# Loading item 0's q, k and mask rows in the projection phase, in buffers shared with the mix, and the shift rows' transfers ahead of the v rows

## The chip, the cores and the metric

The kernel runs on one core of one Trainium2 chip. The metric is the device time of one execution in microseconds (us). The core has five engines that work side by side and meet only at semaphores: TensorE (PE, with its weight loads shown apart as PEld), VectorE (DVE), ScalarE (ACT), GpSimd (POOL) and SyncE (SP). Nearly all DMAs of the stretches told of here are issued by SP, in the order in which they stand in SP's program; they are carried out by 16 DMA engines.

## The reference

Four sequences of 1024 tokens with 512 channels go through an attention layer and a mixture of low-rank experts, each with layer norms and a residual. The change touches the hand-over from the first part of the attention layer to the second.

```python
x = x + layernorm(attn(layernorm(x)))          # 16 heads of 32 channels
x = x + layernorm(ffn(layernorm(x)))           # routed low-rank experts

def attn(x):
    q, k, v = x @ w_q.T, x @ w_k.T, x @ w_v.T  # then split into heads
    q, k = rope(q), rope(k)
    scores = q @ k.T / sqrt(32)
    scores = where(mask, scores, -inf)         # causal in blocks of 64 tokens
    return (softmax(scores) @ v) @ w_o.T
```

## The kernel before

The kernel is written by hand as four phases, each with its own block of instructions for every engine. A block ends only when all engines, SP with its waits for outstanding stores among them, have come to its end; then the next block begins on all of them.

**Projection** (`project_phase`, L111). The 4096 rows are taken in 8 groups (g) of 512. A group has 4 pairs (p), each one a 256-column chunk of q or k, then 4 tiles of v. PE projects a pair (L420), DVE and POOL rotate it (L354, L232), ACT and DVE split it into a high and a low fp32r part (L283, L351), and SP stores the four 256 KB pieces into `qk_cols` in HBM (`store_qk`, L180). `qk_sb` has two buffers, so ACT's split of pair q (L277) waits until the store of pair q-2 has landed. v tiles go to `v_rows` (L189). The normalised, transposed rows `xnT` have two buffers, one for even groups and one for odd. At its end SP waits until every store of q, k and v has landed (L218 to L221).

**Attention** (`attention_phase`, L453). There are 16 items: one sequence and 4 of its heads each. An item needs `qT` and `kT`, 128 partitions wide: three times 32 rows of q or k (high and low parts, one head's 128 KB in six transfers, `load_head`, L562), and from row 96 on 32 mask rows, which come from a small table that ACT rounds to fp32r (L652) and SP copies to all four heads (`spread_aux`, L592). `qT` and `kT` have two buffers, for even and odd items. An item has 48 chunks c:

- a first pass, PE L767 and DVE L689, whose row maxima give shifts; when 16 of its chunks are done (g = 0) and when all 48 are (g = 1), DVE writes the shifts (L691 to L708), PE turns them (L774), ACT stages them (`take_shift`, L658) and SP copies them into two rows of `qT` (`spread`, L583);
- a second pass, PE L784, which needs the shift rows of g = 0 from c = 0 and those of g = 1 from c = 16 on (L781); ACT takes the exponential (L669), POOL writes the low half of it for two chunks at a time (L644), and PE multiplies both halves with v (L798, L800) ten chunks later.

The first pass of item i+1 is interleaved with the second pass of item i. Only item 0's first pass stands alone at the head of the phase (L806). At that point SP issues the mask table, head 0 of item 0, the mask copies, heads 1 to 3, v of item 0, the mask copies of the other buffer, all heads of item 1 (behind waits for the first pass, L565), v of item 1 and then the shift rows. In each later item SP's order (L610 to L634) is: head 3 and v of item i+1, where v waits for the last use of its buffer (L576), then the shift rows of g = 1 of item i, then a store, then the shift rows of g = 0 of item i+1.

**Mix and experts** follow. `EarlyMix` (L1279) holds their first buffers (`w`, `raw`, `ctx_z`, `ctx_y`, `x_in`); they are filled from item 14 on. Before the change they are allocated after the projection and unused until then.

## Time and profile before

| | us |
|---|---|
| median of 3 runs | 2186.4 (2184.26 to 2186.86) |
| the profiled execution, its own time | 2185.56 |
| its span in the profile | 2183.4 |
| projection, to the first instruction of the attention phase | 327.2 |
| attention, item 0's first pass alone | 327.2 to 372.14 |
| attention, the 16 items' second passes | 372.14 to about 948 |
| mix and experts | from about 948 |

TensorE is busy for 2042.5 us of the span (94%), DVE 1529.1 (70%), ACT 1127.7 (52%) and POOL 932.4 (43%), but these are averages over four phases with different limits. The page's line of 40 slices shows two places where PE is far below nine tenths for a slice: the seventh (327 to 382 us), which also has a lower granted clock, and the end of the attention phase. How to read the rows further on: "idle before" in brackets is the time that the engine did nothing just ahead of an instruction, with what released it; a time such as 34.25 for x24 is the length of a run of 24 like instructions; "SPq" is the issuing of a DMA, not its transfer.

### The profile page before, as it was taken

Reading aid. Unit: us, or ns where it says so; the run is one execution under the profiler, and the core shown is the slowest. Engines: PE = TensorE matmul, PEld = TensorE weight load, DVE = VectorE, ACT = ScalarE, POOL = GpSimd, SP = SyncE. Lnnn points to the kernel's source line nnn. Section 1 sums busy time; section 2 is a strip of 40 time slices with the busy share of each in tenths; the row PEclk is TensorE's granted clock in tenths of the full one; section 3 lists DMA queues with packets and bytes.
Section 4 is the critical chain, followed back from the end, with each engine's and each line's share of the span. In section 5 each row is a group of like instructions: output and inputs, shape, how many; then the busy total and the mean of one; then the engine's idle time right before and its main releaser. Section 6 shows DMA issues by size and latency. Waiting matters only on the chain. (4 is left out here: it accounts for less than half of the span.)

```text
span 2183.4 us, 40671 instructions
## 1 busy us (share of the span) xinstructions
PE 2042.5 (94%) x14952; PEld 1722.6 (79%) x14952; DVE 1529.1 (70%) x3465; ACT 1127.7 (52%) x2301; POOL 932.4 (43%) x1099
## 2 busy tenths in 40 slices
PE   6999976999999999879996999999999999999997
PEld 5777764777777777668886899899988899889996
DVE  6676655989888888837884666666666666666665
ACT  4434331666666666646664444444444444444443
POOL 3545531999999999878770000000000000000001
PEclk9999995999999999989996999999999999999999
DMA  6555457444454545148875101111111101111101
GB/s 209 186 171 196 144 176 189 118 132 131 120 132 119 136 115 161 39 150 301 301 270 181 44 20 54 59 54 59 54 54 59 58 20 54 54 59 58 54 20 34
DMA packets 145398, 248.21 MB, mean 114 GB/s; under 512 B 18224, under 2 KB 70512, under 8 KB 145072
## 3 DMA queue, kind: packets, MB, share of 16 engines
q1 hardware_dynamic: 135984, 220.45, 33.9%
q10 hardware_dynamic: 9216, 25.17, 3.0%
q8 instruction: 118, 1.93, 0.4%
q14 instruction: 80, 0.66, 0.1%
HBM read 146.31 MB, written 96.63 MB: 111 GB/s over the span
## 5 line engine op out<-in xcount | busy, mean ns | idle before, releaser
L644 POOL TENSOR_TENSOR b_p_lo<-b_prob 128x896 f16<-128x896 f32 (+2 forms) x384 | 548.9, 1470 | 77.2 <-ACT b_prob L669 77.1
L669 ACT ACTIVATE b_prob<-b_ps_second 128x512 f32<-128x512 f32 (+3 forms) x768 | 364.2, 490 | 181.7 <-PE b_ps_second L784 159.5
L1518 ACT ACTIVATE k_raw<-e_ps_h,k_b_sb 128x256 f32<-128x256 f32 x512 | 240.5, 470 | 420.3 <-PE e_ps_h L1647 420.3
L1635 PEld LDWEIGHTS e_ps_h<-k_w,f_w 128*128 128x128 f32 x3072 | 399.9, 189 | 28.2 <-issue 4.8
L1635 PE MATMUL e_ps_h<-k_w,f_w 128*128 128x256 f32 x3072 | 406.1, 281 | 5.0 <-PEq L34 4.4
L1668 PE MATMUL e_ps_y<-f_w,e_h_hi 128*128 128x512 f32 x1024 | 363.5, 395 | 0.0
L784 PE MATMUL b_ps_second<-b_qT,b_kT 128*128 128x512 f32 (+3 forms) x768 | 328.4, 429 | 18.6 <-DMA b_qT<-b_stage 17.3
L1568 DVE TENSOR_TENSOR k_raw<-k_raw,k_x_in 128x256 f32<-128x256 f32 x256 | 107.8, 421 | 304.5 <-ACT k_raw L1518 304.5
L689 DVE TENSOR_REDUCE b_pmax<-b_ps_first 128x1 f32<-128x512 f32 (+3 forms) x512 | 289.7, 587 | 39.1 <-PE b_ps_first L767 33.8
L1527 ACT ACTIVATE e_h_hi<-k_raw 128x256 fp32r<-128x256 f32 (+1 forms) x512 | 266.5, 521 | 84.6 <-DVE k_raw L1570 84.6
L95 POOL TENSOR_TENSOR e_coef<-e_mean_var,k_norm_consts 128x1 f32<-128x1 f32 x32 | 8.7, 273 | 705.7 <-DVE e_mean_var L1605 705.7
L767 PE MATMUL b_ps_first<-b_kT,b_qT 112*128 112x512 f32 (+3 forms) x768 | 273.3, 366 | 27.4 <-DMA b_kT<-b_aux_r 21.0
L798 PE MATMUL b_ps_ctx<-b_v,b_prob 128*128 128x97 bf16 x2304 | 285.1, 214 | 9.1 <-DVE b_ctx_sb L726 5.4
L798 PEld LDWEIGHTS b_ps_ctx<-b_v,b_prob 128*128 128x128 bf16 x2304 | 183.9, 98 | 131.9 <-issue 72.8
L800 PE MATMUL b_ps_ctx<-b_v,b_p_lo 128*128 128x65 bf16 x2304 | 265.3, 195 | 0.0
L1668 PEld LDWEIGHTS e_ps_y<-f_w,e_h_hi 128*128 128x128 f32 x1024 | 192.9, 188 | 46.0
L1668 PE MATMUL e_ps_y<-f_w,e_h_lo 128*128 128x512 f32 x512 | 202.6, 396 | 0.0
L1576 DVE TENSOR_TENSOR e_h_lo<-k_raw,e_h_hi 128x512 fp32r<-128x512 f32 x256 | 177.2, 692 | 25.6 <-ACT e_h_hi L1527 0.9
L800 PEld LDWEIGHTS b_ps_ctx<-b_v,b_p_lo 128*128 128x128 f16 x2304 | 194.2, 100 | 0.0
L420 PE MATMUL a_ps_qk<-a_xnT,a_w 128*128 128x512 f32 x768 | 183.2, 396 | 1.7 <-DVE a_xnT L340 1.7
L767 PEld LDWEIGHTS b_ps_first<-b_kT,b_qT 112*128 112x128 f32 x768 | 153.0, 202 | 35.4 <-issue 21.4
L784 PEld LDWEIGHTS b_ps_second<-b_qT,b_kT 128*128 128x128 f32 x768 | 147.1, 192 | 28.8 <-DMA b_qT<-b_stage 18.8
(155 smaller groups left out, 3492.8 us busy)
## 6 DMA issues: line engine op xcount, KB each, us to landing
qk_cols<-a_qk_sb SPq DMA_DIRECT2D x128, 256.0 KB
b_qT<-qk_cols SPq DMA_DIRECT2D x192, 128.0 KB, 3.0
b_kT<-qk_cols SPq DMA_DIRECT2D x192, 128.0 KB, 3.3
xnT_tiles<-c_xnT ACTq DMA_DIRECT2D x32, 512.0 KB, 4.2
k_w<-xnT_tiles SPq DMA_DIRECT2D x16, 1024.0 KB, 5.1
v_rows<-a_v_sb SPq DMA_DIRECT2D x32, 388.0 KB, 5.8
b_v<-v_rows SPq DMA_DIRECT2D x16, 776.0 KB, 4.6
a_x_sb<-x SPq DMA_DIRECT2D x16, 512.0 KB, 5.7
```

The source lines that it names most:

```text
L420: last = nc.tensor.matmul(ps_qk[:, u, b], w[:, w_, p, c, b * P:(b + 1) * P], xnT[:, g % 2, x_, c], start=k == 0, stop=k == 3 * CT - 1)
L644: nc.gpsimd.tensor_tensor(p_lo[:, r, :w], prob[:, r, :w], high_half(r)[:, :w], ALU.subtract).then_inc(lo_ready, 1)
L669: nc.scalar.activation(prob[:, r, cols], ps_second[:, n % SB, :width(n)], ACT.Exp, scale=SCALE).then_inc(exp_ready, 1)
L689: nc.vector.tensor_reduce(out, ps_first[:, slot(FIRST, f), :w], AX_X, ALU.max, negate=True).then_inc(first_read, 1)
L767: nc.tensor.matmul(ps_first[:, slot(FIRST, f), :w], qT[0:MROW, u, h, t * P:(t + 1) * P], kT[0:MROW, u, h, k0:k0 + w], start=True, stop=Tru ...
L784: nc.tensor.matmul(ps_second[:, n % SB, :w], kT[0:KQ, u, h, kt * P:(kt + 1) * P], qT[0:KQ, u, h, g * G + t0 * P:(g + 1) * G], start=True, ...
L798: nc.tensor.matmul(ps_ctx[:, m % 2, t * VW:(t + 1) * VW], high_half(r)[:, cols], v3[:, u, kt, h], start=kt == 0 and t == 0, stop=False, sk ...
L800: last = nc.tensor.matmul(ps_ctx[:, m % 2, t * VW:t * VW + 1 + 2 * D], p_lo[:, r, cols], v3[:, u, kt, h, 0:1 + 2 * D], start=False, stop=F ...
L1518: nc.scalar.activation(h[:, f % 2, k], ps_h[:, bank(t, f), 0:G], ACT.Gelu_apprx_tanh, bias=b1_sb[:, f:f + 1]).then_inc((h0_ready, h1_ready ...
L1527: nc.scalar.activation(h_hi[:, b, slots], h[:, b, slots], ACT.Copy).then_inc(hi_ready, 1)
L1635: nc.tensor.matmul(ps_h[:, b, 0:G], wts.w1[:, w_, c, cols], xT[:, u, :, x_, c], start=first, stop=False, skip_group_check=True)
L1668: last = nc.tensor.matmul(ps_y[:, t.u, j], (h_hi, h_lo)[x_][:, b, 2, rows], wts.w2[:, w_, f], start=f == 0 and q == 0, stop=False, skip_gr ...
```

## The change

Item 0's `qT` and `kT` are filled during the projection. The `qT` buffer for even items becomes the memory of `early.w`, which is also the projection's `xnT` buffer for even groups; the `kT` buffer for even items is a new tensor that lives through both phases. Six transfers of 512 KB (32 rows, 4 heads each) replace the 24 of 128 KB: three for `kT` in group 5, three for `qT` in group 7, after the last even group's v is projected. The mask table is loaded in group 1, rounded by ACT in group 2, and copied into `kT` in group 6 and into `qT` in group 7. To make room, the projection's raw weights, one of its `xn`, `xnT` and `qk_sb` buffers are laid into the buffers of `EarlyMix`, which is now allocated first.

In the attention phase SP begins with v of item 0, copies the mask rows for odd items from those of even items, and issues all heads of item 1 without waits. PE waits for one count of the eight transfers instead of one per head. In every item from 1 on the shift rows of g = 1 are issued before v of the next item instead of after it.

```diff
@@ project_phase
-        w_raw = s.sb("w_raw", [P, NW, CT, CHUNK])
+        w_own = s.sb("w_raw", [P, 3, CT, CHUNK])
+        w_raw = [part.rearrange("p (c o) -> p c o", o=CHUNK) for part in (early.raw[:, 0], early.raw[:, 1], early.x_in[:].rearrange("p u o -> p (u o)"))]
+        w_raw += [w_own[:, k] for k in range(3)]
+        n_aux = aux_q.shape[0]
+        aux_raw = w_own[0:n_aux, 0:2].rearrange("p k c o -> p k (c o)")
+        aux_r = early.raw[0:n_aux].bitcast(F32R)
...
-        xnT = s.sb("xnT", [P, 2, 2, CT, G], F32R)
+        xnT = (early.w, s.sb("xnT", [P, 2, CT, G], F32R))
...
+            def load_item0(j, r, part):
+                for u in range(2):
+                    sp.wait_ge(qk_stored[u], 64 * (PAIRS * T // G // 2))
+                if j == 0:
+                    sp.wait_ge(v_projected, GT * (NG - 1))
+                sp.dma_start(item0.rows[j][r * D:(r + 1) * D].bitcast(F32),
+                             qk_cols[j, part, 0:item0.HI * D, 0:T].rearrange("(h d) t -> d h t", d=D)).then_inc(item0.loaded, 16)
+
+            def spread_aux(j):
+                sp.wait_ge(aux_ready, 1)
+                sp.dma_start(item0.rows[j][3 * D:3 * D + n_aux].bitcast(F32),
+                             aux_r[:, j].bitcast(F32).unsqueeze(1).broadcast_to([n_aux, item0.HI, T])).then_inc(item0.loaded, 16)
...
                         store_qk(q - 1)
                     elif g > 0:
                         store_v(GT * g - 1)
+                    if g == 1 and p == 0:
+                        sp.wait_ge(w_lo_ready, NW)
+                        sp.dma_start(aux_raw[:, 0], aux_q).then_inc(aux_loaded, 16)
+                        sp.dma_start(aux_raw[:, 1], aux_k).then_inc(aux_loaded, 16)
+                    if g == NG - 3 and p > 0:
+                        load_item0(1, p - 1, (0, 1, 0)[p - 1])
+                    if g == NG - 1 and p < 3:
+                        load_item0(0, p, (0, 0, 1)[p])
+                    if g in (NG - 2, NG - 1) and p == 3:
+                        spread_aux(NG - 1 - g)
@@ project_phase, ACT
+                    if g == 2 and p == 0:
+                        act.wait_ge(aux_loaded, 32)
+                        nc.scalar.activation(aux_r, aux_raw, ACT.Copy).then_inc(aux_ready, 1)
@@ attention_phase
-        qT = s.sb("qT", [P, 2, HI, T], F32R)
-        kT = s.sb("kT", [P, 2, HI, T], F32R)
+        qT = (item0.rows[0], s.sb("qT", [P, HI, T], F32R)[:])
+        kT = (item0.rows[1], s.sb("kT", [P, HI, T], F32R)[:])
@@ attention_phase, SP
-                if i == 1:
-                    sp.wait_ge(first_done, GT * h + 1)
-                elif i >= 2:
+                if i >= 2:
...
-            load_head(0, 0)
-            sp.wait_ge(aux_ready, 1)
-            spread_aux(0)
-            for h in range(1, HI):
-                load_head(0, h)
             load_v(0)
-            spread_aux(1)
+            for rows in (qT, kT):
+                sp.dma_start(rows[1][AUX:AUX + n_aux].bitcast(F32),
+                             rows[0][AUX:AUX + n_aux, 0:1].bitcast(F32).broadcast_to([n_aux, HI, T])).then_inc(aux_spread, 16)
             for h in range(HI):
                 load_head(1, h)
             load_v(1)
+            sp.wait_ge(aux_spread, 32)
             spread(0, 0)
             spread(0, 1)
...
                 if 1 <= i < ITEMS - 1:
                     load_head(i + 1, HI - 1)
+                if i >= 1:
+                    spread(i, 1)
+                if 1 <= i < ITEMS - 1:
                     load_v(i + 1)
                 if i >= 1:
-                    spread(i, 1)
                     store(i - 1, 1)
@@ attention_phase, PE
-                if g == 0 and t == 0:
-                    pe.wait_ge(qk_loaded[h], 96 * (i + 1))
+                if g == 0 and t == 0 and i >= 1:
+                    pe.wait_ge(qk_loaded[h], 96 * i)
...
-            pe.wait_ge(aux_spread[0], 32)
+            pe.wait_ge(item0.loaded, 16 * 8)
@@ build_program
-        project_phase(nc, consts, t["x"], ...)
         early = EarlyMix(k, C, t["w_ra"].shape[1])
+        with Space(nc, "j_") as j:
+            item0 = FirstItem(j, early, t["cos_cols"].shape[1])
+            project_phase(nc, consts, early, item0, t["x"], ...)
+            attention_phase(nc, consts, early, item0, ...)
         head = ExpertHead(k, early, xnT_tiles, zm_tiles, w_rows, t["b1_cols"])
```

## Rows read from the trace of the kernel before

**Rows 1.** PE's waits over the whole run: us in total, times, longest

```profile
PE b_ps_first L767 <- DMA b_kT<-b_aux_r: 21.0, 1, 21.0
PE b_ps_second L784 <- DMA b_qT<-b_stage: 17.3, 15, 1.4
...
PE b_ps_first L767 <- DMA b_kT<-qk_cols: 6.0, 4, 2.6
```

**Rows 2.** Timeline of the hand-over: start, us, engine, line, count, idle before

```profile
327.20 0.35 SPq L559 DMA_DIRECT2D b_aux_raw<-aux_q  x1
...
327.49 0.31 ACT L649 ACTIVATE b_identity_r<-k_identity 128x128 fp32r<-128x128 f32 x1 [6.93 <-PEq L34]
...
330.23 1.91 ACT L652 ACTIVATE b_aux_r<-b_aux_raw 32x2048 fp32r<-32x2048 f32 x1 [2.43 <-DMA b_aux_raw<-aux_k]
...
339.49 1.51 PE L767 MATMUL b_ps_first<-b_kT,b_qT 112*128 112x128 f32 x4 [20.97 <-DMA b_kT<-b_aux_r]
...
340.05 1.74 DVE L689 TENSOR_REDUCE b_negmax<-b_ps_first 128x1 f32<-128x128 f32 x4 [11.66 <-PE b_ps_first L767]
...
343.56 1.55 PE L767 MATMUL b_ps_first<-b_kT,b_qT 112*128 112x128 f32 x4 [2.56 <-DMA b_kT<-qk_cols]
...
350.35 1.81 DVE L689 TENSOR_REDUCE b_negmax<-b_ps_first 128x1 f32<-128x128 f32 x4 [1.35 <-PE b_ps_first L767]
...
354.55 15.22 DVE L689 TENSOR_REDUCE b_pmax<-b_ps_first 128x1 f32<-128x512 f32 x30 [0.95 <-PE b_ps_first L767]
...
372.14 0.77 PE L784 MATMUL b_ps_second<-b_qT,b_kT 128*128 128x512 f32 x1 [0.33 <-DMA b_qT<-b_stage]
```

**Rows 3.** Stretches of the hand-over: PE, PEld, DVE, ACT, POOL busy (instructions), clock, DMA share, GB/s

```profile
318.50:339.50 21.00, 0.03 (x2) 0.04 (x1) 1.60 (x2) 3.47 (x4) 1.85 (x2) 0.58 0.76 216
...
353.80:368.50 14.70, 14.25 (x31) 8.30 (x30) 13.95 (x28) 0.59 (x1) 0.00 (x0) 0.50 1.04 246
372.00:380.00 8.00, 7.86 (x28) 6.34 (x29) 4.62 (x11) 5.22 (x12) 5.57 (x5) 0.50 0.02 4
```

**Rows 4.** The same columns, for stretches chosen by what the DMA engines carry

```profile
297.00:302.00 5.00, 5.00 (x24) 4.14 (x23) 2.73 (x5) 1.27 (x2) 2.54 (x2) 1.00 0.53 187
...
333.00:338.00 5.00, 0.00 (x0) 0.00 (x0) 0.00 (x0) 0.00 (x0) 0.00 (x0) 0.50 0.91 184
338.00:346.00 8.00, 3.06 (x8) 1.86 (x8) 3.51 (x8) 0.00 (x0) 0.00 (x0) 0.50 1.00 249
...
296.00:319.00 23.00, 21.38 (x94) 17.05 (x92) 13.59 (x20) 7.65 (x13) 10.81 (x9) 1.00 0.51 161
...
328.50:371.00 42.50, 22.16 (x54) 13.90 (x54) 24.36 (x55) 2.50 (x2) 0.00 (x0) 0.50 0.99 240
```

**Rows 5.** DMA issues, 405 to 420 us: count, KB each, us to landing

```profile
b_kT<-qk_cols SPq DMA_DIRECT2D x3, 128.0 KB, 2.9
```

**Rows 6.** Timeline of item 1, SP's issues, ACT's staging and PE at c = 16

```profile
407.45 1.35 SPq L570 DMA_DIRECT2D b_kT<-qk_cols  x3
413.46 0.38 SPq L577 DMA_DIRECT2D b_v<-v_rows  x1
413.88 2.41 SPq L583 DMA_DIRECT2D b_qT<-b_stage  x4
...
409.40 0.59 ACT L658 ACTIVATE b_stage<-b_ps_first 8x512 fp32r<-8x512 f32 x1 [0.41 <-PE b_ps_first L774]
...
418.61 0.51 PE L784 MATMUL b_ps_second<-b_qT,b_kT 128*128 128x512 f32 x1 [1.10 <-DMA b_qT<-b_stage]
```

**Rows 7.** POOL's timeline in the attention phase, three of its runs

```profile
420.55 34.24 POOL L644 TENSOR_TENSOR b_p_lo<-b_prob 128x1024 f16<-128x1024 f32 x24 [1.11 <-ACT b_prob L669]
...
562.92 1.89 POOL L644 TENSOR_TENSOR b_p_lo<-b_prob 128x1024 f16<-128x1024 f32 x1 [1.93 <-ACT b_prob L669]
...
883.52 33.46 POOL L644 TENSOR_TENSOR b_p_lo<-b_prob 128x1024 f16<-128x1024 f32 x23 [1.53 <-ACT b_prob L669]
```

**Rows 8.** Stretch of one whole item, the columns of Rows 3

```profile
406.50:441.85 35.35, 34.25 (x397) 25.87 (x394) 31.45 (x80) 23.83 (x50) 34.24 (x25) 1.00 0.48 129
```

More of the change, by code:

```diff
@@ L108, in make_identity, with project_phase @@
                             base=0, pattern=[[-1, P]], channel_multiplier=1).then_inc(made, 1)
-def project_phase(nc, consts, x, w_qkv, cos_cols, sin_cols, qk_cols, v_rows):
+def project_phase(nc, consts, early, item0, x, w_qkv, cos_cols, sin_cols, aux_q, aux_k, qk_cols, v_rows):
     N, C = x.shape
@@ L134, in project_phase @@
         coef = s.sb("coef", [P, XB, 4])
-        xn = s.sb("xn", [P, 2, C])
-        xnT = s.sb("xnT", [P, 2, 2, CT, G], F32R)
+        xn = (early.ctx_y, s.sb("xn", [P, C]))
+        xnT = (early.w, s.sb("xnT", [P, 2, CT, G], F32R))
         turned = s.sb("turned", [P, 2, 4, G])
         rot = s.sb("rot", [P, 2, 2, G])
-        qk_sb = s.sb("qk_sb", [P, 2, 2, 2, G], F32R)
+        qk_own = s.sb("qk_sb", [P, 3, 2, G], F32R)
+        qk_sb = ((early.ctx_z[:], qk_own[:, 0]), (qk_own[:, 1], qk_own[:, 2]))
         v_rest = s.sb("v_rest", [P, 2, C])
@@ L160, in project_phase @@
         v_stored = s.sems("v_stored", VB)
+        aux_loaded, aux_ready = s.sem("aux_loaded"), s.sem("aux_ready")
         waited = consts.waited
@@ L186, in store_qk @@
                         rows = qk_cols[p // 2, part].rearrange(QK_ROWS, g=2, h=H // 2, b=2)[p % 2, b]
-                        sp.dma_start(rows[:, :, cols], qk_sb[:, u, part, b].bitcast(F32)).then_inc(qk_stored[u], 16)
+                        sp.dma_start(rows[:, :, cols], qk_sb[u][part][:, b].bitcast(F32)).then_inc(qk_stored[u], 16)
             def store_v(m):
@@ L262, in normalise @@
                     act.wait_ge(xT_in_psum, m - 1)
-                nc.scalar.activation(xn[:, m % 2], x_sb[:, m % XB], ACT.Identity, bias=coef[:, m % XB, 3:4],
+                nc.scalar.activation(xn[m % 2][:], x_sb[:, m % XB], ACT.Identity, bias=coef[:, m % XB, 3:4],
                                      scale=coef[:, m % XB, 2:3]).then_inc(xn_ready, 1)
@@ L270, in take_hi @@
                     act.wait_ge(v_projected, GT * (g - 1))
-                nc.scalar.activation(xnT[:, g % 2, 0, :, i * P:(i + 1) * P], ps_xT[:, m % 2], ACT.Copy).then_inc(xT_hi_ready, 1)
+                nc.scalar.activation(xnT[g % 2][:, 0, :, i * P:(i + 1) * P], ps_xT[:, m % 2], ACT.Copy).then_inc(xT_hi_ready, 1)
             def weights_hi(k):
                 act.wait_ge(w_loaded[k], 16)
-                nc.scalar.activation(w[:, 0, k], w_raw[:, k], ACT.Copy).then_inc(w_hi_ready, 1)
+                nc.scalar.activation(w[:, 0, k], w_raw[k], ACT.Copy).then_inc(w_hi_ready, 1)
             def pair_hi(q):
@@ L282, in pair_hi @@
                     act.wait_ge(rotated, 2 * q + b + 1)
-                    nc.scalar.activation(qk_sb[:, u, 0, b], rot[:, u, b], ACT.Copy).then_inc(qk_hi_ready, 1)
+                    nc.scalar.activation(qk_sb[u][0][:, b], rot[:, u, b], ACT.Copy).then_inc(qk_hi_ready, 1)
             def first_part(m):
@@ L406, in transpose @@
                 for c in range(CT):
-                    last = nc.tensor.transpose(ps_xT[:, m % 2, c], xn[:, m % 2, c * P:(c + 1) * P], identity[:])
+                    last = nc.tensor.transpose(ps_xT[:, m % 2, c], xn[m % 2][:, c * P:(c + 1) * P], identity[:])
                 last.then_inc(xT_in_psum, 1)
@@ L419, in project_qk @@
                         for x_, w_ in SPLIT_PAIRS:
-                            last = nc.tensor.matmul(ps_qk[:, u, b], w[:, w_, p, c, b * P:(b + 1) * P], xnT[:, g % 2, x_, c],
+                            last = nc.tensor.matmul(ps_qk[:, u, b], w[:, w_, p, c, b * P:(b + 1) * P], xnT[g % 2][:, x_, c],
                                                     start=k == 0, stop=k == 3 * CT - 1)
@@ L434, in project_v @@
                     for x_, w_ in SPLIT_PAIRS:
-                        last = nc.tensor.matmul(ps_v[:, u].rearrange("p (k o) -> p k o", o=CHUNK), xnT[:, g % 2, x_, c, rows],
+                        last = nc.tensor.matmul(ps_v[:, u].rearrange("p (k o) -> p k o", o=CHUNK), xnT[g % 2][:, x_, c, rows],
                                                 w[:, w_, 4:6, c], start=k == 0, stop=k == 3 * CT - 1)
@@ L450, in _, with attention_phase @@
                     project_v(GT * g + i)
-def attention_phase(nc, consts, early, qk_cols, v_rows, aux_q, aux_k, ctx_rows, x, w_o, w_ra, w1, w2):
+def attention_phase(nc, consts, early, item0, qk_cols, v_rows, aux_q, ctx_rows, x, w_o, w_ra, w1, w2):
     C, N = qk_cols.shape[2:]
@@ L649, in _ @@
             nc.scalar.activation(identity_r[:], identity[:], ACT.Copy).then_inc(id_r_made, 1)
-            act.wait_ge(aux_loaded, 32)
-            n_aux = aux_q.shape[0]
-            nc.scalar.activation(aux_r[0:n_aux], aux_raw[0:n_aux], ACT.Copy).then_inc(aux_ready, 1)
             def take_shift(i, g):
@@ L783, in second_pass @@
                     pe.wait_ge(exp_ready, n - SB + 1)
-                nc.tensor.matmul(ps_second[:, n % SB, :w], kT[0:KQ, u, h, kt * P:(kt + 1) * P],
-                                 qT[0:KQ, u, h, g * G + t0 * P:(g + 1) * G], start=True, stop=True).then_inc(second_done, 1)
+                nc.tensor.matmul(ps_second[:, n % SB, :w], kT[u][0:KQ, h, kt * P:(kt + 1) * P],
+                                 qT[u][0:KQ, h, g * G + t0 * P:(g + 1) * G], start=True, stop=True).then_inc(second_done, 1)
             def with_v(n):
@@ L810, in _ @@
             shift(0, 1)
-            pe.wait_ge(aux_spread[1], 32)
+            pe.wait_ge(aux_spread, 32)
             for n in range(NC * ITEMS + LAG):
@@ L1321, in piece, with __init__ @@
         return src, lambda wts, part: wts.w2[:, part, rows].rearrange("p t o -> p (t o)")
+class FirstItem:
+    HI = 4
+    def __init__(self, s, early, T):
+        qT = early.w[:].rearrange("p a c o -> p (a c o)").rearrange("p (h t) -> p h t", t=T)
+        self.rows, self.loaded = (qT, s.sb("kT0", [P, self.HI, T], F32R)[:]), s.sem("item0_loaded")
 class ExpertHead:
```

30 lines of the change are left out of this document (11 added, 19 removed).

## The prediction

> **What bounds the kernel now.** I read four views in this order. First PE's waits over the whole run: three of them belong to the attention phase's inputs, 21.0 us for item 0's mask rows, 6.0 us for item 0's heads, and 17.3 us in 15 waits of at most 1.4 us for shift rows [rows 1]. They are the only large PE waits that the diff touches, and they lie in two places with different limits, so I took each place by itself.
>
> The first is the hand-over. Its timeline shows the attention block opening at 327.20, but PE's first product of item 0 only at 339.49; then PE does four products per head and waits again for the next head (2.56 us the first time), until DVE ends the fourth head's reduces at 350.35 + 1.81 = 352.16 [rows 2]. Over the 21 us from 318.5 to 339.5 PE did 0.03 us of work [rows 3]. From 354.55 DVE reduces without a gap (30 in 15.22 us) [rows 2]; there DVE is the bound, busy 13.95 of 14.70 us [rows 3]. All this time the DMA engines are full, share 0.99 at 240 GB/s from 328.5 to 371.0 [rows 4], and the second pass starts at 372.14, 0.33 us after PE was ready, released by the shift rows at the end of that stream [rows 2].
>
> The second place is the steady state. In one item of 35.35 us PE is busy 34.25 and POOL 34.24 [rows 8]. POOL's timeline shows the same from its side: runs of 24 instructions, one item's worth, in 34.24 us without a gap, and then a gap of 1.11 us [rows 7]. The gap stands where PE waited 1.10 us at c = 16 for the g = 1 shift rows [rows 6]. There are 15 such runs from 420.55 to 883.52, over items 1 to 14 (item 5 has two), and their gaps sum to 18.7 us [rows 7]. So PE and POOL are level, and each item stops both once.
>
> **Part 1: item 0 loaded early.** Gone from the attention phase: the mask table's loads, ACT's rounding of 1.91 us, 24 head transfers and two mask copies, with every PE wait for them. What is then late at the start is ACT's copy of the identity, done at 327.49 + 0.31 = 327.80 [rows 2]; I let PE start at 327.9. DVE follows PE by 340.05 - 339.49 = 0.56 us; sixteen reduces at 1.81 us per four are 7.24 us [rows 2]; so they end at 335.70 instead of 352.16. From there to the second pass the chain is unchanged (shift, 32 reduces, shift): 372.14 - 352.16 = 19.98 us, less the 0.33 us wait, 19.65. The second pass would start at 355.35, **16.8 us earlier**, 28.15 us after the block opens. I keep the granted clock at 0.50 there, as it was during the reduces and for the first 8 us of the second pass [rows 3]; the reduces set the pace, so the clock is no term.
>
> Does the DMA stream still end before that? It now carries item 1 (24 x 128 KB), two mask copies of 512 KB and two v of 776 KB: 5648 KB, 5.78 MB. At 240 GB/s that is 24.1 us. It begins 1.3 us after the opening, as before, and the release came 372.14 - 371.00 = 1.1 us after its end [rows 2, 4]: 26.5 us after the opening, 1.6 us ahead of PE. At the 184 GB/s of the stretch with the mask copies [rows 4] it would be 31.4 + 2.4 = 33.8 us, 5.7 us late; I take the mean of the like stream, no cost, and keep 5.7 for the range. The waits of PE on the odd items' mask rows, and of SP ahead of the shift rows on the same two copies, come after much of this stream has been issued; they are covered by it.
>
> What is added to the projection: two table loads and ACT's 1.91 us; ACT is busy 7.65 of 23 us in the last group [rows 4], so it is hidden. Eight transfers of 512 KB (0.524 MB): six loads at 249 GB/s are 2.1 us each, two copies at 184 x 1/0.91 = 202 GB/s are 2.6 us each [rows 4]. SP issues each in about 0.6 us (four in 2.41 [rows 6]); queued behind it is the next pair's store. The four in groups 5 and 6 have the v tiles' time to be made up for, and I cost them at nothing; without that cover, ACT's split of a later pair would wait for its buffer. The first of group 7's four meets a queue that is nearly empty between two groups. The other three, 2.1 + 2.1 + 2.6 = 6.8 us, lie in the last 23 us, ahead of stores for which the block waits. There the DMA share stays at 0.53 with 187 GB/s in mid-store, while 338 to 346 shows 1.00 with 249 [rows 4]. Half the DMA time is free, which reads as no cost if the free half takes the transfers; if each store keeps to its own half of the engines and the transfers are spread over all, they queue up on that half. I take the second, because the share does not rise while stores follow one another; the free time on the busy half is then 23 x (1 - 161/187) = 3.2 us [rows 4], so the block **opens 6.8 - 3.2 = 3.6 us later** (ends 0 and 6.8). The Trainium skill (DMA: Bandwidth & Descriptors, section Why a DMA increments its semaphore by 16 and not by 1) says that a transfer is split over the largest number of engines up to 16 that divides the slowest dimension of both sides, and takes the lowest-numbered ones. The stores' slowest dimension is 8 heads, the loads' 32 rows; by that rule stores sit on the same 8 engines and loads on all 16, the share of 0.53 agrees, the free half is no help, and the 3.6 us stand rather than none.
>
> Part 1: 16.8 - 3.6 = **13.2 us** (9.0 to 16.8, or 4.3 with the slow stream as well).
>
> **Part 2: shift rows ahead of v.** In item 1, ACT had staged the shift rows at 409.40 + 0.59 = 409.99, but SP sat at the v issue until 413.46 and issued the four copies from 413.88 to 416.29; PE was released at 418.61, 2.3 us after the last issue [rows 6]. With the new order SP is free from 407.45 + 1.35 = 408.80, so the copies are issued from 410.0 to 412.4. Ahead of them in the DMA queue is only head 3 (landed 2.9 us after its issue [rows 5], 411.7). They land at 412.4 + 2.3 = 414.7; PE needs them at 418.61 - 1.10 = 417.5. v is issued when its buffer comes free, as before, and the store behind it no later. The whole wait goes: 17.3 less the 0.33 counted in part 1, **17.0 us**. Next late are PE and POOL themselves at 34.25 us per item [rows 8]. Bounds: POOL's gaps cap it at 18.7; if a wait for POOL, DVE or the staging comes in its place, it could be nothing. Near the cap, since both engines lose the same 1.1 us at the same point [rows 6, 7].
>
> **Sum.** 13.2 + 17.0 = 30.2 us off the profiled execution's own 2185.56 (2.2 over its span) gives 2155.4; the median of the runs lies 0.8 higher, so 2156.2, in round terms **2156 us**.
>
> **Rivals.**
> 1. *The last stores end much later.* All 6.8 us lie on the block's opening and ACT's last split is held up too; part 1 falls to about 9: 2160. For it: the stores run with few gaps. Against it: the gaps of 3.2 us. 0.12.
> 2. *The shift rows of item 0 land late*, behind item 1's heads: half of the 5.7 us: 2159. For it: a slack of only 1.6 us in the sum. 0.10.
> 3. *A new wait in the steady state.* PE and POOL are within 0.01 us of each other per item, with DVE at 31.45 behind them [rows 8]; without the pause that let the slower one catch up, each stands for the other's jitter, and half of part 2 is lost: 2165. Against it: POOL's runs had no gap within an item [rows 7]. 0.12.
> 4. *Part 2 does not do what it says*: the copies still land after c = 16, behind head 3's transfers: 2156 + 17 = 2173. Against it: 2.8 us of room. 0.03.
> 5. *Slower.* The transfers into 32 rows by 4 heads run on few DMA engines, and the last stores wait behind them on these. Group 7's four take 3 x 2.1 + 2.6 = 8.9 us at 16 engines; at k engines 8.9 x 16/k. Both gains without the drain are 33.8 us, so it decides at about 4 engines (35.6 - 3.2 = 32.4) and loses below; at 2 it costs 71.2 - 3.2 = 68 us: 2220. Against it: the mask copies, of the same shape, ran at a share of 0.91 [rows 4]. 0.03.
> 6. *The clock returns during the reduces*, since PE no longer stops between heads; the first 8 us of the second pass, at 0.50 with POOL busy 5.57 [rows 3], could give back up to 2 us: 2154. 0.05.
>
> **How the numbers follow.** The forecast has 0.55 for itself, with 2152 to 2160 by its bounds. To leave out no more than 2 in 10 the range takes in rivals 1, 2, 3 and 6: **2150 to 2167**. A measurement of this kernel can tell about 0.2% (4.4 us) from no change. Faster than that: all but rival 5 and what I have not thought of, 0.94; within it 0.02; slower 0.04.
>
> **What would show it.** Right: the attention block opens between 329 and 332; PE's first product comes under 1 us later, with no DMA waits between heads; the second pass starts 28 us after the opening; POOL runs without gaps at c = 16 and items take about 34.3 us; PE's wait for shift rows falls from 17.3 us to under 1. Wrong: an opening after 335 (rival 1 or 5); a wait of the first second-pass product on the shift rows (rival 2); items still above 35 us, with the wait under another name (rival 3) or the old one (4).

## The result and the profile after

The changed kernel takes 2148.2 us (median of 4 runs, 2146.28 to 2150.74), the kernel before 2186.6 us beside it: a ratio of 0.9827 (0.981 to 0.9844), or 38.5 us gained. The forecast was 30.2 us and 2156 us, with a range from 2150 to 2167; the time lies 2 us below that range. The profiled execution of the changed kernel took 2149.0 us, its span is 2146.8 us.

The places that the forecast names look like this afterwards. First PE's waits from 340 to 915 us, which is the attention phase behind item 0's sixteen narrow reduces (us in total, times, longest):

```profile
PE b_ps_ctx L816 <- DVE b_ctx_sb L744: 6.2, 1, 6.2
PE b_ps_ctx L816 <- POOL b_p_lo L665: 5.0, 8, 1.5
PE b_ps_first L792 <- DVE b_shiftc L726: 2.2, 1, 2.2
PE b_ps_second L802 <- ACT b_prob L687: 0.5, 3, 0.2
```

The three waits of [rows 1] are gone, the 17.3 us for shift rows among them. The largest one left, 6.2 us for DVE, happens once, in the last item; it comes back below.

The timeline of the hand-over, to be laid beside [rows 2]:

```profile
330.46 0.31 ACT L670 ACTIVATE b_identity_r<-k_identity 128x128 fp32r<-128x128 f32 x1 [10.59 <-PEq L34]
330.71 0.38 SPq L603 DMA_DIRECT2D b_v<-v_rows  x1
...
330.82 7.10 PE L785 MATMUL b_ps_first<-j_kT,k_w 112*128 112x128 f32 x18 [13.00 <-ACT b_identity_r L670]
331.67 6.46 DVE L707 TENSOR_REDUCE b_negmax<-b_ps_first 128x1 f32<-128x128 f32 x16
...
340.52 15.23 DVE L707 TENSOR_REDUCE b_pmax<-b_ps_first 128x1 f32<-128x512 f32 x30 [0.94 <-PE b_ps_first L785]
...
357.59 0.73 PE L802 MATMUL b_ps_second<-k_w,j_kT 128*128 128x512 f32 x1
```

The block opens at 330.46 instead of 327.20. PE then has its first product after 0.36 us, all sixteen reduces run as one row, and the second pass starts 27.1 us after the opening with no DMA in its bracket: at 357.59 instead of 372.14, which is 14.55 us earlier.

POOL's timeline through the phase, to be laid beside [rows 7]:

```profile
370.58 513.08 POOL L665 TENSOR_TENSOR b_p_lo<-b_prob 128x1024 f16<-128x1024 f32 x359 [0.41 <-ACT b_prob L687]
885.85 0.83 POOL L665 TENSOR_TENSOR b_p_lo<-b_prob 128x384 f16<-128x384 f32 x1 [2.18 <-ACT b_prob L687]
888.19 25.23 POOL L665 TENSOR_TENSOR b_p_lo<-b_prob 128x1024 f16<-128x1024 f32 x16 [1.52 <-ACT b_prob L687]
```

Where there were 15 runs with gaps of 18.7 us in sum, there is one run of 359 instructions without a gap. It ends in the last item, with two gaps (2.18 and 1.52 us). And one whole item, in the columns of [rows 3], to be laid beside [rows 8]:

```profile
391.90:426.02 34.12, 34.12 (x397) 25.80 (x395) 31.06 (x80) 23.87 (x50) 34.12 (x25) 1.00 0.49 134
```

PE and POOL are both busy for the whole stretch: 34.12 us instead of 35.35.

In that item, SP, ACT and PE at c = 16 stand as follows, to be laid beside [rows 6]:

```profile
395.42 2.42 SPq L609 DMA_DIRECT2D b_qT<-b_stage  x4
398.87 0.38 SPq L603 DMA_DIRECT2D b_v<-v_rows  x1
...
394.81 0.59 ACT L676 ACTIVATE b_stage<-b_ps_first 8x512 fp32r<-8x512 f32 x1 [0.41 <-PE b_ps_first L792]
...
402.75 0.48 PE L802 MATMUL b_ps_second<-b_qT,b_kT 128*128 128x512 f32 x1
```

ACT has staged the rows at 395.40 and SP issues their transfers 0.02 us later, 4.9 us ahead of PE's use from the last issue's end; the v issue has moved behind them.

From the two profiled executions the whole difference of spans, 36.6 us, can be put together:

| part of the span | before | after | gained |
|---|---|---|---|
| start to the second pass of item 0 | 372.14 | 357.59 | 14.55 |
| from there to POOL's last instruction | 575.72 | 555.83 | 19.89 |
| mix phase | 219.93 | 220.64 | -0.71 |
| experts | 1006.68 | 1003.80 | 2.88 |

What the four rows leave out of the spans, 8.9 us, is the same before and after.

### The profile page after: what moved, and what is told of

It reads as the page before. It is cut to its first block and busy times, and to the rows that moved or that the text cites. A ratio compares the mean times of both kernels' runs of the same rounds, so it can differ in the third digit from the quotient of the medians.

```text
span 2146.8 us, 40657 instructions
## 1 busy us (share of the span) xinstructions
PE 2033.9 (95%) x14952; PEld 1716.1 (80%) x14952; DVE 1522.8 (71%) x3465; ACT 1130.1 (53%) x2301; POOL 934.8 (44%) x1099
## 5 line engine op out<-in xcount | busy, mean ns | idle before, releaser
L802 PE MATMUL b_ps_second<-b_qT,b_kT 128*128 128x512 f32 (+3 forms) x384 | 164.1, 428 | 0.9 <-ACT b_prob L687 0.5
L802 PE MATMUL b_ps_second<-k_w,j_kT 128*128 128x512 f32 (+3 forms) x384 | 163.7, 428 | 0.0
L785 PE MATMUL b_ps_first<-j_kT,k_w 112*128 112x512 f32 (+3 forms) x384 | 138.0, 379 | 13.4 <-ACT b_identity_r L670 13.0
L1527 POOL TENSOR_TENSOR k_raw<-k_raw,k_ctx_y 128x512 f32<-128x512 f32 x32 | 41.3, 1290 | 242.0 <-ACT k_ctx_y L1572 240.4
L785 PE MATMUL b_ps_first<-b_kT,b_qT 112*128 112x512 f32 (+3 forms) x384 | 134.9, 352 | 0.0
```

Source lines behind the costliest of these rows:

```text
L785: nc.tensor.matmul(ps_first[:, slot(FIRST, f), :w], qT[u][0:MROW, h, t * P:(t + 1) * P], kT[u][0:MROW, h, k0:k0 + w], start=True, stop=Tru ...
L802: nc.tensor.matmul(ps_second[:, n % SB, :w], kT[u][0:KQ, h, kt * P:(kt + 1) * P], qT[u][0:KQ, h, g * G + t0 * P:(g + 1) * G], start=True, ...
```

## The experiments

The theory is the one of the prediction: two gains that add up, one in the hand-over (smaller by what three transfers cost that stand among the last stores) and one in the items (POOL's gaps). The open questions were whether the two are independent, what sets the block's opening, what bounds the items now, and where the 2.9 us in the experts come from.

**Part 1 alone: the old order of shift rows and v.**

```
                 if 1 <= i < ITEMS - 1:
                     load_head(i + 1, HI - 1)
-                if i >= 1:
-                    spread(i, 1)
                 if 1 <= i < ITEMS - 1:
                     load_v(i + 1)
                 if i >= 1:
+                    spread(i, 1)
                     store(i - 1, 1)
```

> Part 1 alone: the changed kernel with the old order in the attention phase (v rows ahead of the g = 1 shift rows). Theory (two gains with nothing in common, 14.5 us at the hand-over and about 19.8 in the items, the rest of the difference of the two profiles chance in the mix and the experts): the second pass starts near 357.6 us, POOL has a gap of about 1.2 us at c = 16 in each of items 1 to 14, 18 to 19 us in all, and the time is about 2172 us. Rival (the new places of the buffers also make the later phases faster): 2168 to 2170 us, with the mix and experts 2 to 4 us shorter than in the kernel before.

2170.7 us, ratio 0.9928 (0.9909 to 0.9946): 15.6 us off. The block opens at 331.03 and the second pass starts at 358.17. PE's waits for shift rows are back (PE's waits from 300 to 955 us), and POOL's runs of 24 with them (three rows of its timeline):

```profile
PE b_ps_second L801 <- DMA b_qT<-b_stage: 8.5, 7, 1.6
PE b_ps_second L801 <- DMA k_w<-b_stage: 8.1, 7, 1.3
```

```profile
406.20 34.26 POOL L664 TENSOR_TENSOR b_p_lo<-b_prob 128x1024 f16<-128x1024 f32 x24 [1.27 <-ACT b_prob L686]
441.61 34.26 POOL L664 TENSOR_TENSOR b_p_lo<-b_prob 128x1024 f16<-128x1024 f32 x24 [1.15 <-ACT b_prob L686]
476.94 34.27 POOL L664 TENSOR_TENSOR b_p_lo<-b_prob 128x1024 f16<-128x1024 f32 x24 [1.07 <-ACT b_prob L686]
```

The gaps of items 1 to 14 sum to 18.7 us again, as in the kernel before. The time lies between what the theory and the rival expect; which of them is right on the experts is settled by the second profile of the kernel before, further down.

**Part 2 alone: the kernel before with shift rows ahead of v.** The two lines `if i >= 1:` and `spread(i, 1)` are moved ahead of `load_v(i + 1)` in the kernel before; nothing else.

> Part 2 alone: the kernel before with only the shift rows issued ahead of the v rows. Theory: the second pass starts at 372 us as before, POOL runs without gaps from item 1 to item 14, all 18.7 us of its gaps go (not the 17.0 forecast), about 1 us more in item 15, and the time is 2167 us. Rival (a wait for POOL or DVE takes part of its place, and the changed kernel owes the rest to part 1): 2170 to 2175 us, with gaps of POOL or waits of PE on DVE left in the items.

2163.0 us, ratio 0.9901 (0.9881 to 0.9921): 23.3 us off, an interval from 17 to 26. The second pass starts at 372.26, as in the kernel before, behind the same wait for the mask rows (21.0 us). POOL then runs through:

```profile
384.51 476.76 POOL L646 TENSOR_TENSOR b_p_lo<-b_prob 128x1024 f16<-128x1024 f32 x334 [0.36 <-ACT b_prob L671]
862.47 2.47 POOL L646 TENSOR_TENSOR b_p_lo<-b_prob 128x896 f16<-128x896 f32 x2 [1.21 <-ACT b_prob L671]
866.76 33.48 POOL L646 TENSOR_TENSOR b_p_lo<-b_prob 128x1024 f16<-128x1024 f32 x23 [1.82 <-ACT b_prob L671]
```

Only two gaps are left in items 1 to 14, 3.0 us together, and they are not of the shift rows. PE waits once for a head of item 15:

```profile
861.11 0.33 PE L769 MATMUL b_ps_first<-b_kT,b_qT 112*128 112x128 f32 x1 [3.22 <-DMA b_kT<-qk_cols]
```

From 862.2, 1.1 us after this wait, the granted clock is at its lower level (1.2 GHz) for 3.4 us. The profiled execution took 2167.56 us, 4.5 more than the median. So each part does its own work: 15.6 + 23.3 = 38.9 us alone, 38.5 together, where each of these figures is known to within some 4 us.

**The changed kernel again**, unedited, for a second profile.

> The changed kernel once more, to see what of its time is chance. Theory: the attention phase opens within 0.5 us of 330.5, the second pass starts within 0.5 us of 357.6, POOL's run without gaps has the same length within 1 us; what differs from the first profile lies in the mix and the experts, 2 us either way; 2146 to 2151 us. Rival (the 2.9 us of the experts are part of the change): their length stays at 1003.8 within 0.5 us and the time at 2148 within 1 us.

2149.4 us, ratio 0.9832 (0.9809 to 0.9854). The block opens at 333.52, 3.1 us later than in the first profile, and the second pass starts 27.1 us after that again, at 360.66. The 0.5 us that the expectation allowed is missed by far: the same program can differ by 3 us in when its last store has landed. The span is 2147.3 us all the same: the mix takes 218.4 us here and not 220.6.

**All four transfers of the last group at its start.**

```
-                    if g == NG - 1 and p < 3:
-                        load_item0(0, p, (0, 0, 1)[p])
-                    if g in (NG - 2, NG - 1) and p == 3:
-                        spread_aux(NG - 1 - g)
+                    if g == NG - 1 and p == 0:
+                        for r in range(3):
+                            load_item0(0, r, (0, 0, 1)[r])
+                        spread_aux(0)
+                    if g == NG - 2 and p == 3:
+                        spread_aux(1)
```

> The changed kernel with all three q transfers and the mask copy of group 7 issued at its first pair, where the DMA engines are idle for some 3 us, instead of one behind each pair's stores. Theory (the last stores queue behind them on the same DMA engines): the attention phase opens 2 to 3 us earlier, at 327.5 to 328.5 us, the second pass at about 355, and the time is 2 to 3 us under the changed kernel's of this call. Rival (the last stores end later for another reason, or the early queue holds up the first pair's store instead): it opens within 0.5 us of 330.5.

2148.4 us, ratio 0.9829 (0.9807 to 0.9851), so no change, and the opening is at 330.79, as the rival has it. Putting the transfers ahead does not bring the end forward: the stores behind them wait, and ACT waits for a store before it can refill its buffer (ACT's timeline):

```profile
309.90 1.15 ACT L315 ACTIVATE k_ctx_z<-a_rot 128x512 fp32r<-128x512 f32 x2 [9.94 <-DMA qk_cols<-a_qk_sb]
```

**Three transfers fewer.**

```
-                    if g == NG - 1 and p < 3:
-                        load_item0(0, p, (0, 0, 1)[p])
-                    if g in (NG - 2, NG - 1) and p == 3:
-                        spread_aux(NG - 1 - g)
+                    if g == NG - 1 and p == 0:
+                        load_item0(0, 0, 0)
+                    if g == NG - 2 and p == 3:
+                        spread_aux(1)
...
-            pe.wait_ge(item0.loaded, 16 * 8)
+            pe.wait_ge(item0.loaded, 16 * 5)
```

> The changed kernel without three of the eight transfers of 32 rows that now stand among the stores: two of item 0's q transfers and the mask's copy of the projection's last group are left out, so item 0's output is of other data. Theory (these transfers run on the stores' own engines, work-conserving, and the block ends when the last store has landed): they took about 2.1, 2.1 and 2.6 us on those engines, shared with the stores, so the attention block opens 3 to 6 us earlier than in the changed kernel, at 326.3 to 327.5 us, and the second pass begins near 354. Rival (the later opening comes from the shared buffers, from SP's time to issue, or from the other transfers): the block still opens at 330 or later. The rest of the items runs as in the changed kernel, without gaps on POOL.

2138.2 us in one run. The block opens at 325.18:

```profile
325.18 0.31 ACT L670 ACTIVATE b_identity_r<-k_identity 128x128 fp32r<-128x128 f32 x1 [6.49 <-PEq L34]
```

That is earlier than either theory or rival had it, and as early as in the kernel before, which opened at 327.20, 326.34 and 325.77 in the profiles of its old hand-over. The five kernels with all eight transfers in place (the changed kernel twice, part 1 alone, the loads first, and the one with less POOL work below) open at 330.46, 333.52, 331.03, 330.79 and 331.32, 331.4 on average. The three transfers thus cost 6.2 us by this average (5.3 against the first profile), of the 6.8 us that they would need by themselves. Of the 3.2 us that the prediction took off for free time among the stores, 0.6 to 1.5 are there. This price rests on one profile with fewer transfers, and one program's opening can differ by 3 us; the opening is still earlier than all five. The rival (buffers, issue time) falls. Of the 10 us by which this kernel is faster, 5.3 are the earlier opening; 3.8 are between the start of the second pass and POOL's end (551.99 instead of 555.83 us), where the gaps in the last item are missing; the rest is in the phases behind.

**The same three transfers in pieces of 8 rows.** Each of the two q transfers and the mask's copy becomes four transfers, with the same bytes.

```
+            def load_item0_in_four(r, part):
+                for a in range(0, D, 8):
+                    sp.dma_start(item0.rows[0][r * D + a:r * D + a + 8].bitcast(F32),
+                                 qk_cols[0, part, 0:item0.HI * D, 0:T].rearrange("(h d) t -> d h t", d=D)[a:a + 8]).then_inc(item0.loaded, 16)
...
-                        load_item0(0, p, (0, 0, 1)[p])
+                        load_item0_in_four(p, (0, 0, 1)[p])
```

> The changed kernel with those three transfers (two of q, the mask's copy) each cut into four of 8 rows, same bytes, same packets of 4 KB. The Trainium skill (DMA: Bandwidth & Descriptors, section Why a DMA increments its semaphore by 16 and not by 1) would put a transfer whose slowest dimension has 8 rows on 8 engines. Theory (what counts is the load of the engines on which the stores run): if 8 rows land on those same engines, they have another 6.8 us of work, and the block opens at 337 to 340 us; ScalarE may wait for a store before it can refill a buffer. Rival (what counts is the bytes in flight as a whole): the bytes are the same and the block opens within 2 us of the changed kernel's 330.5 to 333.5.

2149.2 us in one run; the block opens at 332.98, inside the span of the five openings above, not at 337 to 340. The theory behind the expectation falls, as far as one run can tell. The stretch from 308 to 320 us in four kernels (the columns of [rows 3]): before, changed, three transfers fewer, pieces of 8 rows:

```profile
308.00:320.00 12.00, 9.38 (x41) 7.11 (x39) 6.83 (x11) 5.36 (x10) 5.96 (x5) 1.00 0.51 155
```

```profile
308.00:320.00 12.00, 8.68 (x37) 6.52 (x36) 6.12 (x9) 5.93 (x10) 6.00 (x6) 1.00 0.72 200
```

```profile
308.00:320.00 12.00, 7.50 (x32) 5.55 (x30) 4.95 (x7) 5.31 (x9) 7.08 (x6) 1.00 0.61 202
```

```profile
308.00:320.00 12.00, 9.01 (x33) 6.83 (x31) 4.03 (x7) 3.94 (x7) 6.00 (x5) 0.86 0.52 196
```

With pieces of 8 rows the DMA share is 0.52, as with stores alone (0.51), and with transfers of 32 rows it is 0.72; yet the bytes per second are the same, 196 and 200 GB/s. A larger share moved no more, and a smaller one moved no less. The Trainium skill (DMA: Bandwidth & Descriptors, section Why a DMA increments its semaphore by 16 and not by 1) would put pieces of 8 rows on 8 engines; the share of 0.52 agrees with it. The trace does not name the engines that carried a packet. That is a rule on where a transfer runs, and the price did not follow from it. ACT had to wait 4.8 us for a store here, which the changed kernel's first profile does not have and its second has with 2.3 us. What sets the 200 GB/s was not tried.

**Less work on POOL.** Its last instruction of each item does 128 columns in place of 384, so a part of the low half of the probabilities is left out.

```
                 r, w = n // 2 % (RP // 2), width(n) + width(n + 1)
+                if n % NC == NC - 2:
+                    w = P
```

> The changed kernel with POOL's last instruction of each item at 128 columns in place of 384 (a part of the low half of the probabilities is left out), some 0.55 us less POOL work per item. Theory (PE and POOL are each within 0.2 us of the period, so neither alone sets it): PE's period of an item stays near 34.07 us, POOL shows gaps of about 0.4 us per item, and the last item's POOL work ends only about 2 us earlier than in the changed kernel. Rival (POOL alone sets the period): the period falls by the 0.55 us to 33.5 or 33.6 us, and the attention phase ends about 8 us earlier, so the time falls by 0.4%.

2149.6 us (2147.93 to 2152.35), no change. One item, as above, and two rows of POOL's timeline:

```profile
406.00:440.06 34.06, 34.06 (x394) 25.79 (x393) 31.06 (x80) 23.82 (x51) 33.82 (x25) 1.00 0.49 134
```

```profile
371.00 33.82 POOL L667 TENSOR_TENSOR b_p_lo<-b_prob 128x1024 f16<-128x1024 f32 x24 [0.41 <-ACT b_prob L689]
405.06 33.82 POOL L667 TENSOR_TENSOR b_p_lo<-b_prob 128x1024 f16<-128x1024 f32 x24 [0.24 <-ACT b_prob L689]
```

POOL is 0.43 us shorter per item and idles 0.24 us, and PE is still busy throughout, at 34.06 us. From the opening to POOL's end it takes 580.6 us instead of the 583.0 and 581.9 of the changed kernel's two profiles, 1.4 to 2.4 us less, close to the 2 us expected. So in this kernel PE sets the item, and POOL waits for it. In the changed kernel neither waits for the other from item 1 to item 14: PE takes 34.1 us per item there, from 391.90 to 869.02 in 14 items, and POOL 34.2, so POOL falls behind PE by some 0.15 us in each, from 3.2 to 5.2 us, and it is POOL that ends the phase. No wait for shift rows is left that an order of transfers could take away; a wait for a head of item 15, 0.5 us, is left in this profile, as is one of 3.2 us in that of part 2 alone.

**The kernel before again**, for a second profile.

> The kernel before again, for a second profile. Theory (that its experts took 1006.68 us and the changed kernel's 1003.80 is chance, as the order of work there is the same): the experts take anything from 1003.5 to 1006.7 us, and the attention block opens at 326 to 328 us with POOL's gaps of items 1 to 14 adding up to 17 to 20 us. Rival (the change altered the experts): 1006.7 us again.

2184.2 us in one run. The experts, in the first and second profile of the kernel before and in the changed kernel (the columns of [rows 3]):

```profile
1174.71:2181.39 1006.68, 988.90 (x6240) 889.31 (x6240) 644.54 (x1461) 482.88 (x1063) 81.08 (x160) 0.99 0.16 50
```

```profile
1176.47:2180.01 1003.54, 985.00 (x6240) 885.17 (x6240) 644.89 (x1461) 483.44 (x1063) 81.38 (x160) 0.99 0.17 50
```

```profile
1140.98:2144.78 1003.80, 986.65 (x6240) 886.67 (x6240) 644.85 (x1461) 484.07 (x1063) 81.35 (x160) 0.99 0.17 50
```

The unchanged code takes 1006.68 us once and 1003.54 us the next time. The 2.9 us of the table are no effect of the change: from the first to the last instruction on the experts' own tiles it is 1003.4 us in the first profile of the kernel before, and 1000.0 to 1001.3 in the other ten, of old and new kernels alike. In this profile the attention block opens at 325.77, and the second pass starts at 372.41 all the same; POOL's gaps in items 1 to 14 sum to 23.7 us, above the 17 to 20 expected, with four stretches of 3.4 us at the lower clock in them (at 418.8, 562.2, 599.7 and 886.4), each within 1.0 us of the end of PE's wait for shift rows; the last item has no gap.

**The last stores waited for behind the opening.** Three transfers fewer showed that the opening follows the DMA traffic at the projection's end. In the changed kernel 9.4 us lie between POOL's last instruction (321.1) and the opening, and what the block waits for in them is the landing of stores, whose data items 0 to 11 do not read. So the last four v stores are issued at the head of SP's attention block, the waits for all stores stand behind item 1's loads (those for the first sequence's stores ahead of the loads that read them), and the buffers that these stores read live on through the attention phase.

```
+        self.qk_own, self.v_sb = s.sb("qk_sb", [P, 3, 2, 512], F32R), s.sb("v_sb", [P, 4, 16, 97], BF16)
+        self.qk_stored, self.v_stored, self.v2_ready = s.sems("qk_stored", 2), s.sems("v_stored", 4), s.sem("v2_ready")
...
-            store_v(NT - 1)
-            for u in range(2):
-                sp.wait_ge(qk_stored[u], 64 * (NPAIR // 2))
-            for u in range(VB):
-                sp.wait_ge(v_stored[u], 16 * (NT // VB))
...
+            for m in range(NT - 4, NT):
+                sp.wait_ge(item0.v2_ready, m + 1)
+                sp.dma_start(v_rows[m * P:(m + 1) * P, :], item0.v_sb[:, m % 4].rearrange("p h w -> p (h w)")).then_inc(item0.v_stored[m % 4], 16)
...
-            for h in range(HI):
+            for h in range(HI - 1):
                 load_head(1, h)
-            load_v(1)
             sp.wait_ge(aux_spread, 32)
             spread(0, 0)
+            load_head(1, HI - 1)
...
+            load_v(0)
             spread(0, 1)
+            load_v(1)
+            for u in range(2):
+                sp.wait_ge(item0.qk_stored[u], 64 * (N // G * 2))
+            for u in range(4):
+                sp.wait_ge(item0.v_stored[u], 16 * (NT // 4))
```

> The changed kernel with the wait for the last stores moved: the last four v stores are issued at the head of SP's attention block, the waits for all stores stand behind item 1's loads, the buffers that these stores read and their semaphores live on through the attention phase, and SP's first loads are in a new order (mask copies, three heads of item 1, shift rows of half 0, the fourth head, v of item 0, shift rows of half 1, v of item 1). Theory (after the projection the attention block waits for nothing but the landing of the last stores, about 9 us from POOL's last instruction to the opening, and the second pass follows 27 us after the opening): the block opens at 321 to 323 us, the second pass begins at 348 to 350, the rest is unchanged, and the time falls by 8 to 10 us to about 2140 (2137 to 2143). Rival (the transfers set the start of the second pass: the stores take the DMA engines until about 330, and the mask copies and three heads of item 1, 3.4 MB, only then begin, so the landing of the mask rows or the shift rows is late): the second pass begins at 354 or later with PE waiting for a DMA ahead of it, and at most 4 us are gained.

2138.2 us (2136.2 to 2139.06), a ratio to the kernel before of 0.9784 (0.9767 to 0.98): faster than both kernels. Against the changed one it is 10.0 us by the medians, and 8.3 us by what each gained over the kernel before beside it (46.8 and 38.5). Its hand-over (timeline):

```profile
321.68 4.68 SPq L618 DMA_DIRECT2D v_rows<-j_v_sb  x4
321.70 0.31 ACT L680 ACTIVATE b_identity_r<-k_identity 128x128 fp32r<-128x128 f32 x1 [1.54 <-PEq L34]
...
322.34 6.83 PE L795 MATMUL b_ps_first<-j_kT,k_w 112*128 112x128 f32 x18 [4.22 <-DMA k_w<-k_raw]
322.92 6.46 DVE L717 TENSOR_REDUCE b_negmax<-b_ps_first 128x1 f32<-128x128 f32 x16
...
348.83 0.73 PE L812 MATMUL b_ps_second<-k_w,j_kT 128*128 128x512 f32 x1
```

The block opens at 321.68, 0.3 us after POOL's last instruction, the second pass starts at 348.83, again 27.1 us later and without a DMA wait, and that is 8.8 us earlier than in the changed kernel. The rival falls. In this profile the stretch from there to POOL's end is 3.2 us shorter as well (552.7 instead of 555.8): the last item has no gaps on POOL (more on these at the end).

## Why the prediction was right or wrong

**The places and mechanisms were right.** Both waits were found where they were said to be, both went, and nothing took their place in the changed kernel. Of what was to show it: the opening lies between 329 and 332 (330.46; 333.52 the second time), PE's first product comes 0.36 us later, no DMA wait stands between the heads, the second pass starts 27.1 us after the opening (28 said), POOL's gaps at c = 16 are gone, items take 34.1 us (34.3 said), and the wait for shift rows is not in the list. Rivals 2 to 6 did not happen; of rival 6, the granted clock stayed at 0.50 from 330.5 to 357.6. Rival 1 happened in part: in the second profile the block opens 6.3 us after the 327.20 and ACT waits 2.3 us for a store.

**What failed is the size of the sum, and the range.** The forecast for the profiled execution was 2155.4, it took 2149.0, so 6.4 us are to be explained; another 1.6 us lie between the profiled executions and the medians (the forecast put the median 0.8 above the profiled execution, and that of the changed kernel lies 0.8 below).

- *Part 2, 17.0 us said, 19.9 measured: 2.9 us, the largest share, and above the cap of 18.7.* The step that failed is the pricing of the pause: the 17.0 are the length of PE's waits, but what ended the phase was POOL, which got back all of its 18.7 us of gaps and 1.1 us more. The 1.7 us between 17.0 and 18.7 are no waits. They lie at items 5 and 6, where POOL's gaps are 2.4 and 1.7 us instead of some 1.2: just behind PE's wait for shift rows in item 5 the granted clock fell to 0.50 for 3.4 us (rows at the end), and PE's own work took longer. The prediction read "item 5 has two" and did not ask why. The 1.1 us come from the last item, where PE stops once for DVE and POOL then has gaps of 4.8 us before and 3.7 after. Without pauses POOL begins that item 5.2 us behind PE (874.2 less 869.0) and not 3.2 (908.0 less 904.8), and so has more in stock when PE stops; that this is the reason is not shown, but of the eight profiles with these gaps the four in which POOL is 2.8 to 3.2 us behind have 4.8, and the four with 4.8 to 5.2 us have 3.7.
- *The experts and the mix, 2.2 us.* The sum took the phases that the diff does not touch as constant. The second profile of the kernel before shows 1003.5 us for the same experts that took 1006.7 in the profile from which the prediction was made. This was not to be seen in one profile, but a range that holds only terms of the change is too narrow by what untouched phases vary.
- *Part 1, 13.2 us said, 14.55 in the first profile, so 1.35 us; 13.7 by averages* (second pass at 372.3 in three profiles of the old hand-over, 358.6 in five of the new one). The drain of the last stores, 3.6 us said, is 3.3 us in the first profile, but 4.2 on average from the 327.20 on which the sum was made (331.4 less 327.2), and 5.0 from the average opening of the old hand-over (326.4). By three transfers fewer its price is 5.3 to 6.2, near the upper end of 6.8: the term for free time among the stores, 3.2, was too large, and that 3.6 came out near 3.3 is luck. Its reason is not borne out either: the transfers were to queue up on the half of the engines that the stores use, and pieces of 8 rows, meant to run on that half alone, changed nothing that can be told from chance. The lower bound of 9.0 is not 16.8 less 6.8, which is 10.0; no row gives the other 1.0. On the other side, the chain from the opening to the second pass is 27.1 us and not 28.15. Most of that is the sixteen reduces: 6.46 us, where 7.24 was worked out from fours of 1.81 us that each stood behind a wait for a head [rows 2]; in one row a four takes 1.62 us.
- *The slack of the DMA stream, 1.6 us*, was enough: PE had no DMA wait at the second pass in any of the kernels with the new hand-over.

What stays open: why the whole moves about 200 GB/s with stores and loads mixed, at shares from 0.52 to 0.72, what moves the last store's landing by 3 us between two profiles of one program, and why the lower clock follows some of PE's waits and not others.

## What to carry to other kernels

Where two engines lose the same pause, size the gain by all the gaps of the one that ends the phase, and not by the wait that one engine reports: here the gaps also held what a lower clock cost behind a pause, which no list of waits shows. A gap that is larger than its like is worth a look at the clock before it goes into a sum. Transfers put ahead of stores that a block waits for cost most of their own time here (5.3 to 6.2 of 6.8 us), although the DMA engines were busy for only half of the time; look first whether that wait has to stand at the block's end at all, for moving it was worth another 8 to 10 us. And a second profile of the unchanged kernel tells how far untouched phases wander, which belongs into the range.

## What the runs showed of the hardware

The second pass of the old hand-over began at 372.14, 372.26 and 372.41 in three profiles, although the block opened at 327.20, 326.34 and 325.77. Its DMA stream, which sets that start, moved 240, 235 and 232 GB/s in them (from 1.3 us behind the opening to 371); why it was slower behind an earlier opening is not shown.

In items 1 to 14 the granted clock falls to 0.50, the 1.2 GHz level, seven times in the eleven profiles, for 3.4 us each time, and always just behind a wait of PE. The one of the first profile of the kernel before (PE's timeline, then a stretch in the columns of [rows 3]):

```profile
560.45 0.50 PE L784 MATMUL b_ps_second<-b_qT,b_kT 128*128 128x512 f32 x1 [1.39 <-DMA b_qT<-b_stage]
```

```profile
560.90:564.30 3.40, 3.40 (x21) 2.45 (x20) 1.75 (x5) 1.79 (x3) 1.47 (x2) 0.50 0.01 2
```

Six of the seven, one, one and four in the three profiles with the old order, begin within 1.0 us of the end of a wait of 1.2 to 1.5 us for shift rows; the seventh is the one behind the 3.22 us wait of part 2 alone. Most waits of the same length are followed by none, and the profiles without such waits have none. So the pauses cost more than their own length, some 1.3 to 1.6 us of POOL's gaps for each fall.

The last item has a pause of its own. While POOL is busy without a gap, DVE's first subtraction for the mix's weights (L765) takes 8.83 us in the changed kernel's first profile, where a like one takes 0.68 in POOL's gap. PE waits 6.16 us for the DVE result that stands behind it (DVE's and PE's timelines):

```profile
873.30 8.83 DVE L765 TENSOR_TENSOR k_w<-k_raw,k_w 128x512 fp32r<-128x512 f32 x1 [1.90 <-ACT k_w L695]
884.46 0.26 PE L816 MATMUL b_ps_ctx<-b_v,b_prob 128*128 128x97 bf16 x1 [6.16 <-DVE b_ctx_sb L744]
884.86 0.68 DVE L765 TENSOR_TENSOR k_w<-k_raw,k_w 128x512 fp32r<-128x512 f32 x1
```

The clock falls only then (the columns of [rows 3]): PE stops at 878.30, the clock falls at 880.7, and POOL's gaps begin at 883.7.

```profile
869.00:880.70 11.70, 8.13 (x103) 6.12 (x99) 9.63 (x9) 8.10 (x19) 11.70 (x9) 1.00 0.01 4
880.70:891.00 10.30, 6.54 (x48) 4.80 (x48) 6.46 (x13) 3.75 (x8) 6.60 (x6) 0.50 0.09 25
```

In the second profile of the kernel before the same subtraction takes 0.81 us, PE has no such stop, and POOL has no gap:

```profile
914.54 0.81 DVE L747 TENSOR_TENSOR k_w<-k_raw,k_w 128x512 fp32r<-128x512 f32 x1 [1.89 <-ACT k_w L677]
```

All eleven profiles fall in with this. In the eight with gaps (3.7 or 4.8 us) the subtraction takes 8.0 to 8.8 us and PE stops for 4.6 to 6.2. In the three with none (three transfers fewer, the last version, and the second profile of the kernel before) no subtraction takes more than 5.0 us and PE stops for 2.6 us at most. One program shows both, so a single profile says nothing about a change within 5 us there; why the subtraction takes so long in one execution and not in another, with POOL busy in both, was not tried, nor whether the two kernels with an early second pass avoid it by more than chance.
